# Masking the attention maxima on VectorE instead of TensorE

**Profile.** How to read it: one execution, slowest core, us unless ns; L and a number is a source line. 1 busy time by engine, 2 the same in 40 slices (tenths; PEclk the granted TensorE clock), 3 DMA queues, 4 the chain that set the end, 5 groups by cost and what they waited for, 6 DMA issues and landing times.

```text
span 991.9 us, 18189 instructions
## 1 busy us (share of the span) xinstructions
PE 888.6 (90%) x4826; PEld 388.4 (39%) x4858; DVE 607.6 (61%) x1244; ACT 430.9 (43%) x632; POOL 226.8 (23%) x406
## 2 busy tenths in 40 slices
PE   6988268999999999999999999899994799999796
PEld 3534112333343333333333333245552344444332
DVE  3654476788887888878888888337777011111166
ACT  0221203666666665666656666654441133323100
POOL 3422201212222122221222212214444000000263
PEclk9999757999999999999999999999997799999899
DMA  7223231011100111001110010046673344444376
GB/s 255 88 89 126 73 105 33 29 47 48 42 23 28 46 46 40 22 30 46 46 39 22 30 46 1 22 138 196 231 257 143 116 144 131 132 143 129 109 230 230
DMA packets 48392, 92.99 MB, mean 94 GB/s; under 512 B 6768, under 2 KB 18544, under 8 KB 46832
## 3 DMA queue, kind: packets, MB, share of 16 engines
q1 hardware_dynamic: 37056, 64.65, 20.8%
q0 software_dynamic: 5120, 16.78, 5.1%
q10 hardware_dynamic: 6192, 11.27, 3.0%
HBM read 57.43 MB, written 32.77 MB: 91 GB/s over the span
## 4 chain that ended last, share of the span: by engine, by line
PE 70%; DVE 10%; DMA 7%; issue 6%; SPq 4%; ACT 2%; DVEq 0%; POOL 0%; POOLq 0%; ACTq 0%
PE ot L1139 14%; PE sm L1255 14%; PE sm L1100 13%; PE st L1123 12%; DVE pmax L861 4%; PE sm L1098 3%; PE st L1079 3%; SPq L375 3%; PE st L1191 3%; DMA q_parts<-early 2%; PE st L1247 2%; PE sm L1111 2%; DMA attn<-experts_out,gpos 1%; DMA k_parts<-early 1%; DVE nmax L859 1%
## 5 line engine op out<-in xcount | busy, mean ns | idle before, releaser
L676 ACT ACTIVATE arena<-st 128x1024 f32<-128x1024 f32 (+3 forms) x384 | 297.2, 810 | 207.6 <-PE st L1123 206.0
L861 DVE TENSOR_REDUCE pmax<-sm 128x1 f32<-128x512 f32 (+3 forms) x432 | 272.9, 669 | 52.7 <-PE sm L1100 50.0
L1100 PE MATMUL sm<-k_ring,arena 96*128 96x512 bf16 (+3 forms) x768 | 224.3, 339 | 25.8 <-issue 20.4
L1123 PE MATMUL st<-arena,k_ring 99*128 99x512 bf16 (+3 forms) x768 | 189.9, 329 | 4.4 <-issue 3.6
L1139 PE MATMUL ot<-arena,v_ring 128*32 128x512 f32 (+3 forms) x1536 | 164.3, 500 | 0.2 <-POOL arena L580 0.2
L580 POOL TENSOR_SCALAR_AFFINE_SELECT arena<-arena 128x512 f32<-128x512 f32 x128 | 81.6, 637 | 355.8 <-ACT arena L676 355.8
L1255 PE MATMUL sm<-arena,early 128*128 x312 | 142.3, 600 | 0.1
L859 DVE TENSOR_REDUCE nmax<-sm 128x1 f32<-128x384 f32 (+3 forms) x176 | 104.9, 639 | 21.1 <-PE sm L1100 18.2
L1023 DVE TENSOR_TENSOR early<-sm,attn 128x512 f32<-128x512 f32 x39 | 27.0, 692 | 135.2 <-PE sm L1255 135.2
L1100 PEld LDWEIGHTS sm<-k_ring,arena 96*128 96x128 bf16 x768 | 71.7, 99 | 96.1 <-DVE pmax L861 69.1
L1123 PEld LDWEIGHTS st<-arena,k_ring 99*128 99x128 bf16 x768 | 67.7, 98 | 64.6 <-ACT arena L676 30.0
(11 more groups left out here) (134 smaller groups left out, 705.9 us busy)
## 6 DMA issues: line engine op xcount, KB each, us to landing
early<-routed SPq DMA_DIRECT2D x39, 256.0 KB, 2.9
experts_out<-early ACTq DMA_DIRECT2D x39, 256.0 KB, 2.9
arena<-we SPq DMA_DIRECT2D x8, 1024.0 KB, 7.0
q_parts<-early SPq DMA_DIRECT2D x48, 128.0 KB
arena<-q_parts SPq DMA_DIRECT2D x16, 384.0 KB
attn<-xT SPq DMA_DIRECT2D x4, 1024.0 KB, 10.1
arena<-q_parts SPq DMA_DIRECT2D x16, 256.0 KB
x_res<-x SPq DMA_DIRECT2D x16, 256.0 KB, 3.3
```

The lines of the kernel that those rows point to most:

```text
L676: nc.scalar.activation(probs[:, s % 3, 2 * hp:2 * hp + 2, 0:w], st[:, 2 * hp:2 * hp + 2, 0:w], ACT.Exp, scale=SCALE).then_inc(exp_done, 1)
L861: return nc.vector.tensor_reduce(dst, src, AX.X, ALU.max)
L1100: ins = nc.tensor.matmul(sm[:, par, col:col + w], q_ring[0:ROWS, r, q_col(h, qt * P):q_col(h, qt * P) + P], k_ring[0:ROWS, r, k0:k0 + w], ...
L1123: ins = nc.tensor.matmul(st[:, h, 0:CH - c0], k_ring[0:MROW + 3, r, kb * P:(kb + 1) * P], q_ring[0:MROW + 3, r, q_col(h, half * CH) + c0:q ...
```

**Starting point.**

| what | us |
|---|---|
| median of 3 runs | 995.84 (994.75 to 998.92) |
| span of the profiled execution | 991.9 |
| PE busy | 888.6 (90%) |
| DVE busy | 607.6 (61%) |
| ACT busy | 430.9 (43%) |
| POOL (GpSimd) busy | 226.8 (23%) |

**Reference program.**

```python
scores = jnp.einsum('bkgqd,bkmd->bkgqm', qg, k) / np.sqrt(HEAD_DIM)
causal = jnp.tril(jnp.ones((s, s), dtype=bool))
scores = jnp.where(causal, scores, -jnp.inf)
attn = jax.nn.softmax(scores, axis=-1)
out = jnp.einsum('bkgqm,bkmd->bkgqd', attn, v)
...
x = _layernorm(x + attention(x))
x = _layernorm(x + experts(x))
```

**Patch.** For maximum uses that hold one head and lie on the diagonal (query tiles 2 and 3 of each half, 384 and 512 columns; 16 uses a unit), PE leaves out the mask matmul. DVE adds a mask, kept in SBUF in a buffer that is idle in this stage, in one instruction that adds, scales, writes its elementwise result to an unused buffer and returns the reduction. For half 0 it negates and takes the minimum. Uses with two or four heads keep PE's mask.

```diff
+def masked_by_dve(half, blocks):
+
+    return len(blocks) == 1 and blocks[0][2] == half * CH
...
+        hide = z[:, 0]
+        hidden = [x1[:, 0], x1[:, 1], x1_out[:, 0], x1_out[:, 1]]
...
+            pool.memset(hide, 0.0).then_inc(const_step, 1)
+            pool.wait_ge(const_step, 6)
+            pool.affine_select(out=hide[:, CH - P:CH], in_=hide[:, CH - P:CH], compare_op=ALU.is_ge, fill=MASKED,
+                               base=0, pattern=[[-1, P]], channel_multiplier=1).then_inc(const_ready, 1)
...
-            def reduce_use(half, u, idx_par):
+            def reduce_use(half, u, idx_par, k):
...
+                if masked_by_dve(half, blocks):
+                    dst = nmax[:, 0, h0 * 4 + rem:h0 * 4 + rem + 1] if half == 0 else pmax[:, h0 * 4 + rem, 1:2]
+                    dve.wait_ge(sm_free, k - len(hidden) + 1)
+                    dve.sem_inc(alone, 1)
+                    junk = hidden[(h0 + rem * G) % len(hidden)][:, 0:n]
+                    sign, first, op = (-1.0, -MASKED, ALU.min) if half == 0 else (1.0, MASKED, ALU.max)
+                    return nc.vector.tensor_tensor_reduce(junk, sm[:, idx_par, 0:n], hide[:, CH - n:CH],
+                                                          sign, first, ALU.add, op, dst)
...
-                    diag = chunk == use[1]
+                    diag = chunk == use[1] and not masked_by_dve(use[1], blocks)
```

More of the change, by code:

```diff
@@ L510, in _ @@
             pool.memset(before[:, :], 1.0).then_inc(const_step, 1)
-            pool.wait_ge(const_step, 5)
+            pool.memset(hide, 0.0).then_inc(const_step, 1)
+            pool.wait_ge(const_step, 6)
+            pool.affine_select(out=hide[:, CH - P:CH], in_=hide[:, CH - P:CH], compare_op=ALU.is_ge, fill=MASKED,
+                               base=0, pattern=[[-1, P]], channel_multiplier=1).then_inc(const_ready, 1)
             for m in (ident, identb):
@@ L529, in _ @@
                                pattern=[[1, E], [-1, E]], channel_multiplier=0).then_inc(const_ready, 1)
-            pool.wait_ge(const_ready, 15)
+            pool.wait_ge(const_ready, 16)
             pool.iota(tnum[:, :, :], pattern=[[1, TILES], [0, E]], base=0, channel_multiplier=0,
@@ L646, in _ @@
             act.sem_inc(v_kept, 2)
-            act.wait_ge(const_ready, 16)
+            act.wait_ge(const_ready, 17)
             for b in range(B):
@@ L871, in use_banks @@
                     if use[0] == "mx":
-                        reduce_use(use[1], use[2], par).then_inc(sm_free, 1)
+                        reduce_use(use[1], use[2], par, base + k).then_inc(sm_free, 1)
                         if use[1] == 1 and use[2] + 1 == len(MAXUSES[1]):
@@ L1155, in unit @@
                         bank_use(seq[k], bank(k), n, (r + 1) % RING, NPRO + n * NUSE + k, n * 2 + 3 - seq[k][1])
-            pe.wait_ge(const_ready, 16)
+            pe.wait_ge(const_ready, 17)
             pe.wait_ge(v_kept, NCHUNK + 2)
```

**Forecast.** The prediction took TensorE to bound the attention stage, with VectorE close behind. From 995.8 us it took off 12 for the mask matmuls and added 4 for the new uses: 988 us, range 975 to 1004.

**After the run.** Change in run time: +2.1%.

The changed kernel took 1016.74 us (median of 4 runs, 1014.34 to 1024.92) against 996.61 us of the kernel before in the same session: a ratio of 1.021, 95% interval 1.017 to 1.025, some 20 us slower. The span of the profiled execution grew from 991.9 to 1014.3 us.

What follows compares the result with a forecast made beforehand.

Steps and rivals of the forecast that it cites:

- TensorE sets the pace in the attention stage: Attention stage: chain of waits 70% PE and 10% DVE, the mask's matmul alone 3%; VectorE about eight tenths busy.
- 256 mask matmuls go: TensorE, attention: 16 mask matmuls a unit over 16 units, about 0.06 us each, 15.4 us, 12 us on the path.
- The second operand from SBUF is nearly free: VectorE's masked maxima: reading a second operand adds little, 692 ns for an addition against 688 ns for the reduction at 512.
- the overlap of back-to-back maxima: VectorE: reductions back to back take 643 ns against 688 alone; losing this costs 11.5 us, a third counted, 4 us.
- The mask's making at the start is free: Kernel start, GpSimd: one small memset and select to make the mask, taken as costing nothing.
- The sum, 12 saved and 4 paid: Whole kernel: 995.8 less 12 for dropped mask matmuls plus 4 for the new uses, about 988 us.
- The strongest way to the other side: Masked stretches: instruction 120 ns or more dearer, VectorE sets pace, 31 us arrive, some 20 land, near 1004; slower: 0.25.

**Why the prediction was wrong.**

The main cause of the slowdown is that VectorE's loop grew too long to stay loaded. The change puts two instructions more into every masked maximum, 96 into a pass of three units. At each jump back VectorE then stands, 2.80 to 2.85 us in the trace, while instructions are loaded (21 packets inside the loop against 1 before, one of them starting in each gap); the units there take 34.70 us instead of 31.46. With one unit a pass instead of three, and nothing else altered, the changed kernel took 999.3 us instead of 1016.7, and the gaps and the loads were gone; the kernel before, given five units a pass, got the same gaps and took 1005.1 us instead of 997.0. That is shown, not argued. As compiled, the loop's body has about 280 instructions in the kernel before, 380 in the changed one and 470 with five units a pass: 280 ran without loads, 380 did not. Whether the place of the body in memory plays a part beside its length was not tried.

The Trainium skill's page "Runtime: NRT & Kernel Launch", section "Instruction fetch mechanics", states the rule: "A taken branch whose target isn't in the current 2-page window forces a DMA fetch of the target page before execution can continue". The trace agrees: a stall of 2.85 us at a jump back, with a packet of instructions loaded in it.

Point by point:

- *TensorE sets the pace in the attention stage and VectorE is close behind.* It held: the chain stayed PE's, and a stop of 2.85 us on VectorE stopped PE for 3.17 us, since only two banks lie between them.
- *256 mask matmuls go at 0.06 us each, 15.4 us, of which 12 count.* The direction held, the size did not: with the masks left out and nothing in their place a unit lost 0.46 us, 7.3 us over 16 units and under half of the 15.4; the measured times put it nearer 5 us. Where the rest was hidden was not tried.
- *The second operand from SBUF is nearly free.* It held: 689 ns against 688 ns at 512 columns.
- *The rest of the new use costs 11.5 us if it loses the overlap of back-to-back maxima, 45 ns a use, and a third of that, 4 us, lands.* Mis-sized: the separate wait costs 0.32 us a unit and the rest of the new use 0.26, together 0.58 x 16 = 9.3 us (about 8 by the measured times). The overlap itself was misread: three reductions in 1.93 us, the last of 0.69, start 0.62 us apart and not 0.643, so it is worth 0.07 us. And it is lost in another way than was feared. The new instruction can follow another at the same 0.62 us, its accumulator read beside it. But VectorE now starts 0.22 us after the end of the matmul it waits for, against 0.03, and with two banks the third use in a row meets this again: three took 2.06 us. With the separate wait alone, ahead of plain reductions, the start came 0.15 us after the matmul, and three took 2.04. How the 0.26 divides between the instruction, its read and the wait for the unused buffer stays open.
- *The mask's making at the start is free.* Not separated: the first unit of the loop began at 165.3 and 165.7 us in the two traces with the change and at 162.7 to 164.7 us in the six without it, so at most a few us lie there.
- *The sum, 12 saved and 4 paid.* This is the step that failed: it counted what each use costs to execute, and had no term for where the added instructions lie, inside a loop. Without that term the balance is 7.3 saved against 9.3 paid by the units, and the change is not the gain of 8 us that was forecast but slightly behind (999.3 us, ratio 1.0018); the missing term is 17.4 us (1016.7 less 999.3, from two sessions) and settles the outcome.
- *The strongest way to the other side, an instruction dearer by 120 ns that makes VectorE the pace setter, 1004 us.* The kernel did end on that side, but not in that way: the instruction is no longer than the reduction.

Of the 17.4 us, the two profiled executions show 16.1 in the attention units (487.1 us with three units a pass, 471.0 with one). The four units behind a jump back are 13.0 of it (4 x (34.70 - 31.46)). A gap does not cost its whole length: where TensorE's granted clock stayed at 1.00 behind it, a gap of 2.80 us made the unit 2.2 us longer; in the three units where the clock fell the loss was 3.2 to 4.1 us. Another 2.9 is that all 14 units after the first start from 31.46 us and not from the 31.25 that they take with one unit a pass; why was not tried.

**What to carry to other kernels.**

Count the instructions that a change adds to an engine's loop body, and not only their time: here a body that had outgrown what stays loaded paid at each jump back, on all engines that waited for this one. In the trace it looks like an idle time ended by "issue" in front of the loop's first instruction, at each jump back, with instruction transfers in the middle of the run. Before giving up on a change that shows it, roll the loop tighter: here one unit a pass gave back some 17 of 20 us. And price the wait of an instruction that needs one of its own: here it cost 0.3 us a unit, about as much as all the rest of the new use.

**What the runs showed of the hardware.**

- TensorE's granted clock was 0.57 in the 4 us after a gap in which PE was busy 1.79 of 4 us, and was back at 1.00 in the 4 us after that. Behind another gap, with PE busy 1.78 of 4 us, it stayed at 1.00.
- The addition with maximum ran as two instructions, 689 ns and a read of 83 ns (81 to 85 over all 256). Where its scores were ready it followed itself at 0.62 us, as the plain reduction does (three in 1.93 us, the last of 0.69).
- The page "VectorE: DVE Perf Modes" of the Trainium skill, section "Two Vector instructions with no wait between them", says that "an op that also writes out its accumulator is two instructions, the main one and an accumulator read"; the trace agrees, with VectorE's count up from 1244 to 1500.
- Where VectorE was idle, a plain reduction began 0.03 us after the end of its matmul, 0.15 us after it with the wait on an instruction of its own, and the new instruction behind such a wait 0.22 us after it. On the whole the wait cost about 20 ns a use (0.32 us over 16 uses).
